# Lookup passes without accumulation, a summing pass for each pair of columns, and a count taken by TensorE

### What is the reference?

```python
edge_index = jnp.stack([src, dst])
x = _layernorm(x + L0(x, edge_index, ...))   # MLP of (x[dst], x[src]-x[dst]), mean by dst
x = _layernorm(x + L1(x, edge_index, edge_weight, W, b))
# L1: prop(v) = segment_sum(w_hat[:, None] * v[src], dst);  Tx1 = prop(x);  Tx2 = 2*prop(Tx1) - x
#     relu(x @ W[0] + Tx1 @ W[1] + Tx2 @ W[2] + b)
```

### Which lines change?

The compare writes its marks without accumulating. `d_delta` gets one more column, of ones in its first part and zeros in its second, so that the matmul's column 196 is the number of marked partitions. The product pass no longer accumulates. A copy takes the two counts of a unit from PSUM to `above`, and a new pass, `sum_places`, behind the unit's next compare, reduces the products of both columns to `below`. `hits` gets a second buffer, and a new semaphore, `v_sum`, orders its reuse.

```diff
-        d_delta = sb("d_delta", [P, 2, T], F16)
+        d_delta = sb("d_delta", [P, 2, T + 1], F16)
...
-        hits = sb("hits", [P, 2, T])
+        hits = sb("hits", [P, 2, 2, T])
...
-                        ins = pe.matmul(dq_ps[:, j * T:(j + 1) * T], leT[:, b, j * P:(j + 1) * P],
+                        ins = pe.matmul(dq_ps[:, j * (T + 1):(j + 1) * (T + 1)], leT[:, b, j * P:(j + 1) * P],
                                         d_delta[:, part, :], start=(part == 0), stop=(part == 1))
...
+            dve.memset(d_delta[:, 0, T:T + 1], 1.0)
+            dve.memset(d_delta[:, 1, T:T + 1], 0.0)
...
-                    ins = dve.tensor_scalar(le[:, b, j, :], d_first[:, :], src4[:, bass.ds(t, 1)], 0.0,
-                                            ALU.is_le, ALU.add, accum_out=above[:, bass.ds(t, 1)])
+                    ins = dve.tensor_scalar(le[:, b, j, :], d_first[:, :], src4[:, bass.ds(t, 1)], None, ALU.is_le)
                 ins.then_inc(v_le, 1)
 
-            def count(c, u):
-
-                U = c * UNITS + u
+            def count(c, u, s):
+
+                U, b = c * UNITS + u, (s + u) % 2
                 need(dve, t_dq, U + 1)
-                need(dve, v_cnt, U)
+                need(dve, v_sum, U - 1)
                 for j in range(2):
-                    t = c * C + (2 * u + j)
-                    ins = dve.scalar_tensor_tensor(out=hits[:, j, :], in0=dq_ps[:, j * T:(j + 1) * T],
-                                                   scalar=src4[:, bass.ds(t, 1)], in1=place[:, :], op0=ALU.is_equal,
-                                                   op1=ALU.mult, accum_out=below[:, bass.ds(t, 1)])
-                ins.then_inc(v_cnt, 1)
+                    dve.scalar_tensor_tensor(out=hits[:, b, j, :], in0=dq_ps[:, j * (T + 1):j * (T + 1) + T],
+                                             scalar=src4[:, bass.ds(c * C + (2 * u + j), 1)], in1=place[:, :],
+                                             op0=ALU.is_equal, op1=ALU.mult)
+                dve.tensor_copy(above[:, bass.ds(c * C + 2 * u, 2)],
+                                dq_ps[:, 0:2 * (T + 1)].rearrange("p (j t) -> p j t", j=2)[:, :, T]).then_inc(v_cnt, 1)
+
+            def sum_places(c, u, s):
+
+                U, b = c * UNITS + u, (s + u) % 2
+                need(dve, v_cnt, U + 1)
+                dve.tensor_reduce(below[:, bass.ds(c * C + 2 * u, 2)], hits[:, b, :, :], AX, ALU.add).then_inc(v_sum, 1)
...
             def look_A(c, u, s):
-                count(c, u)
+                count(c, u, s)
                 compare(c, u + 2, s)
+                sum_places(c, u, s)
...
-            need(dve, v_cnt, 2 * LOOPS * UNITS)
+            need(dve, v_sum, 2 * LOOPS * UNITS)
```

More of the change, by code:

```diff
@@ L282, in build @@
         v_cnt = sem("v_cnt")
+        v_sum = sem("v_sum")
         v_m = sem("v_m")
@@ L1077, in _ @@
             dve.memset(dst_up[:, :], -1).then_inc(v_pad, 1)
-            for q in (v_le, v_cnt, v_m, v_y, v_idx, v_di, v_y1, v_y2, v_dxc, v_dx1, v_dh, v_dxc2, v_od, v_z,
+            for q in (v_le, v_cnt, v_sum, v_m, v_y, v_idx, v_di, v_y1, v_y2, v_dxc, v_dx1, v_dh, v_dxc2, v_od, v_z,
                       v_fh, v_fxc, v_o, v_step, v_ss, v_dss, v_dss2, v_fss,
@@ L1121, in _ @@
             link(dve.tensor_tensor(d_diff[:, :], d_diff[:, :], last_up[:, :], ALU.subtract))
-            link(dve.tensor_scalar(d_delta[:, 0, :], d_diff[:, :], 0.25, None, ALU.mult))
-            dve.scalar_tensor_tensor(out=d_delta[:, 1, :], in0=d_diff[:, :], scalar=0.25, in1=d_delta[:, 0, :],
+            dve.memset(d_delta[:, 0, T:T + 1], 1.0)
+            dve.memset(d_delta[:, 1, T:T + 1], 0.0)
+            link(dve.tensor_scalar(d_delta[:, 0, 0:T], d_diff[:, :], 0.25, None, ALU.mult))
+            dve.scalar_tensor_tensor(out=d_delta[:, 1, 0:T], in0=d_diff[:, :], scalar=0.25, in1=d_delta[:, 0, 0:T],
                                      op0=ALU.mult, op1=ALU.subtract)
@@ L1220, in _ @@
             for u in range(UNITS):
-                count(0, u)
+                count(0, u, 0)
                 compare(0, u + 2, 0)
+                sum_places(0, u, 0)
             dve.wait_ge(s_wts, 16 * WT_DMAS)
```

### Where does the old version spend its time?

One profiled execution on the slowest core, in us unless ns is written; L12 is line 12 of the kernel. 1 busy time (PEld: TensorE's weight loads), 2 busy tenths in 40 slices (PEclk: granted clock), 3 DMA queues, 4 the chain that ended last, 5 costly groups with the idle time before them and its releaser, 6 DMA issues.

```text
span 1306.2 us, 11442 instructions
## 1 busy us (share of the span) xinstructions
PE 525.4 (40%) x2415; PEld 395.6 (30%) x2415; DVE 744.5 (57%) x1695; ACT 306.9 (23%) x580; POOL 953.3 (73%) x994
## 2 busy tenths in 40 slices
PE   1465554445555556233231312332220467455500
PEld 1243332223333233222221212222220466445500
DVE  6665444545544567777777766777665555433420
ACT  0142222222222222222222221222221222112100
POOL 6777777777777775477767775777777777777775
PEclk9997776777777776666656556666665555555555
DMA  1211111111111110122222221222211000000000
GB/s 30 52 14 20 13 20 20 20 20 20 20 20 20 20 20 22 48 85 87 87 86 80 87 57 46 74 73 73 73 44 43 14 12 12 11 11 11 11 11 8
DMA packets 44549, 48.88 MB, mean 37 GB/s; under 512 B 21097, under 2 KB 41200, under 8 KB 44528
## 3 DMA queue, kind: packets, MB, share of 16 engines
q0 software_dynamic: 31488, 15.74, 7.9%
q1 hardware_dynamic: 12880, 32.82, 7.0%
q10 hardware_dynamic: 160, 0.10, 0.0%
HBM read 26.52 MB, written 22.52 MB: 38 GB/s over the span
## 4 chain that ended last, share of the span: by engine, by line
POOL 59%; issue 23%; PE 5%; DMA 5%; DVE 5%; SPq 1%; ACT 1%; POOLq 0%; DVEq 0%; ACTq 0%
POOL x_ring L492 23%; POOL y_ring L492 23%; POOL out_dram L573 12%; DMA y_ring<-y_by_slot,si_ring 2%; PE bank L783 2%; DMA brow<-in_L_gnn_b_dram 2%; SPq L392 1%; PE bank L654 1%; DVE sc_in L1296 1%; PE bank L661 1%; PE bank L773 1%; DVE bank L1272 1%; DMA y_by_slot<-j_y,j_i 0%; DVE sc_out L1208 0%; PE bank L647 0%
## 5 line engine op out<-in xcount | busy, mean ns | idle before, releaser
L492 POOL DMA_INDIRECT y_ring<-y_by_slot,si_ring x392 | 370.1, 944 | 128.8 <-issue 126.4
L573 POOL DMA_INDIRECT out_dram<-o_ring,di_ring x196 | 192.6, 983 | 61.3 <-issue 60.4
L492 POOL DMA_INDIRECT x_ring<-in_x_dram,si_ring x196 | 193.2, 986 | 59.7 <-issue 59.4
L492 POOL DMA_INDIRECT x_ring<-in_x_dram,di_ring x196 | 191.9, 979 | 60.6 <-issue 60.3
L1195 DVE SCALAR_TENSOR_TENSOR hits<-bank,src,place 128x196 f32<-128x196 f32 x196 | 74.8, 419 | 209.7 <-PE bank L620 204.9
L737 PE MATMUL bank<-ident,x1d 128*128 128x128 f32 x196 | 43.4, 377 | 256.4 <-DVE x1d L1283 256.4
L737 PEld LDWEIGHTS bank<-ident,x1d 128*128 128x128 f32 x196 | 34.7, 200 | 259.8 <-issue 243.9
L783 PE MATMUL bank<-wf,ZT 128*128 128x32 f32 x392 | 87.9, 392 | 27.8 <-ACT ZT L1025 27.8
L783 PEld LDWEIGHTS bank<-wf,ZT 128*128 128x128 f32 x392 | 88.1, 332 | 33.3 <-ACT ZT L1025 33.3
L639 PE MATMUL bank<-ident,x_ring 128*128 128x128 f32 x98 | 26.8, 416 | 174.2 <-DMA x_ring<-in_x_dram,si_ring 165.0
L753 PEld LDWEIGHTS bank<-wd,x1T 128*128 128x128 f32 x392 | 79.9, 281 | 3.9
(11 more groups left out here) (264 smaller groups left out, 1278.5 us busy)
## 6 DMA issues: line engine op xcount, KB each, us to landing
xin<-in_x_dram SPq DMA_DIRECT2D x13, 960.0 KB
out_dram<-od SPq DMA_DIRECT2D x13, 960.0 KB
y_ring<-y_by_slot,si_ring POOLq DMA_INDIRECT x392
y_by_slot<-T SPq DMA_DIRECT2D x27, 224.0 KB, 2.0
x_ring<-in_x_dram,di_ring POOLq DMA_INDIRECT x196, 2.4
x_ring<-in_x_dram,si_ring POOLq DMA_INDIRECT x196, 2.4
out_dram<-o_ring,di_ring POOLq DMA_INDIRECT x196, 2.1
brow<-in_L_gnn_b_dram SPq DMA_DIRECT2D x1, 192.0 KB
```

What stands on the lines that cost most here:

```text
L492: nc.gpsimd.indirect_dma_start(out=ring, out_offset=None, in_=table, in_offset=bass.IndirectOffsetOnAxis(ap=idx[:, s, k:k + 1], axis=0)).t ...
L573: nc.gpsimd.indirect_dma_start(out=out[:, :], out_offset=bass.IndirectOffsetOnAxis(ap=di_ring[:, s, k:k + 1], axis=0), in_=o_ring[:, s, k, ...
```

### What were the times without the change?

| what | value |
|---|---|
| time, median of 3 runs | 1306.51 us (1302.88 to 1309.0) |
| the profiled execution: its own time, its span | 1307.98 us, 1306.2 us |
| busy: TensorE, VectorE, ScalarE, GpSimd | 525.4, 744.5, 306.9, 953.3 us |
| mean granted clock of TensorE | 0.647 |
| chain that ended last, by engine | POOL 59%, issue 23%, PE 5%, DMA 5%, DVE 5% |
| slots computed on VectorE; taken up by GpSimd | from 499.36 us; from 511.83 us |
| GpSimd's longest wait, between the first and second stage | 19.7 us |

### Faster or slower?

The kernel needs nearly the same time, 0.41% more.

| | before | after |
|---|---|---|
| time, median of 20 runs each | 1302.93 us (1300.89 to 1310.12) | 1310.16 us (1308.87 to 1312.2) |
| the profiled execution: time, span | 1307.98 us, 1306.2 us | 1311.16 us, 1309.0 us |
| busy: VectorE, GpSimd | 744.5, 953.3 us | 779.5, 957.0 us |
| first gather to the slots' copy on GpSimd (the first stage) | 505.8 us | 509.7 us |
| from there to the last scatter | 784.7 us | 784.0 us |

The ratio, of the means, is 1.0041, 95% interval 1.0029 to 1.0053: the changed kernel is slower by 0.4%. So the two traces differ by 2.8 us where the medians differ by 7.2.

What follows compares the result with a forecast made beforehand. The prediction took GpSimd's back-to-back indirect DMAs to bound the kernel, with added VectorE work in idle time. Only gather stretches, 16 us becoming 10 to 25, could move the end: 1309 us, range 1299 to 1320.

Steps and rivals of the forecast that it cites:

- GpSimd bounds the kernel: Whole kernel: GpSimd issues one indirect DMA after another from start to end; 196 first-stage gathers take 193.2 us busy.
- VectorE's work is beside it: First stage: 20 to 40 us more VectorE work over 98 pairs, all in idle time; VectorE waited 204.9 us for TensorE.
- a unit's passes ahead of the norm pass: First-stage lookup on VectorE: a pair of columns takes 1.2 us before and 1.4 to 1.6 us after.
- the reduction of 392 elements: New VectorE pass for each pair of columns: at most about 0.8 us, likely about 0.55.
- the end moves only by how long a gather takes: First-stage gathers: 0.94 us undisturbed, 1.39 us where one begins under an operation with two SBUF operands.
- the term that carries the sum: First-stage gathers: stretches of about 42 ns x 392 = 16 us in all may become 10 to 25.
- the compare without an accumulator may hold GpSimd a little: First-stage lookup: the unaccumulated compare on VectorE may hold GpSimd a little too; no size given.
- The way to the faster side: First stage: moved operations miss the gathers' beginnings, half the stretches vanish, time 1298 us; faster by over 0.5% given 0.14.
- The forecast of 1309 us: Whole kernel's time after the change, range 1299 to 1320; within 0.5% given 0.56, slower 0.30.

### Why the prediction came out right, and where it was short

The main cause of the measured outcome is that the changed lookup moves VectorE's two-operand passes against the beginnings of GpSimd's gathers. The first stage is 392 indirect gathers in a row on GpSimd. A gather that begins while VectorE is in an operation with two SBUF operands ends 0.75 to 0.82 us after that operation, instead of taking 0.94 us. In the traces the stretches over 0.94 us sum to 15.8 us before and 19.8 us after, and the first stage grew by 3.9 us, from 505.8 to 509.7 us; what follows it took 784.7 and 784.0 us. Over eight traces of five kernels the first stage is 489 to 490 us plus its stretches; four traces of the kernel before have 505.3 to 506.2 us of it, the one of the changed kernel 509.7 us. Sorted by pass, the scan and the product with `rcnt` went from 3.3 to 11.9 us of stretches.

Two experiments show it. With the loop's two-operand passes replaced by one-source passes, the kernel before took 1296.87 us and the changed one 1296.70 us, with first stages of 493.9 and 493.3 us: the difference between them is gone, though VectorE was busy for 254 and 285 us of the same 460 us. And with the summing pass moved behind the norm passes, which leaves the work as it is and starts the scan earlier against the gathers, the changed kernel's stretches fell from 19.8 to 15.2 us, its first stage from 509.7 to 505.1 us and its median from 1310.16 to 1307.34 us.

The page "SBUF — State Buffer" of the Trainium skill, section "Who interferes with whom", states that a VectorE instruction with two SBUF inputs contends with a GpSimd instruction that reads SBUF. The traces agree: 1.75 us for a gather under a scan, 0.94 us beside a pass of one source. The same section reports that `tensor_tensor` was not seen to stall a DMA, and infers why; for these indirect gathers the measurement decides against it, with 1.40 us for one that began under a `tensor_tensor`.

Point by point:

- That GpSimd bounds the kernel and that VectorE's work is beside it was right. VectorE's busy time rose by 35.0 us (20 to 40 were forecast), a unit's passes ahead of the norm pass take 1.59 us against 1.22 us (1.4 to 1.6 forecast), the reduction of 392 elements took 0.553 us (0.55 forecast), and in the runs with the two-operand passes replaced all this cost no time that they show.
- That the end moves only by how long a gather takes was right, and so was the term that carries the sum: the 16 us of stretches were to become 10 to 25, and became 19.8. The 16 us came from the mean of one half of the gathers, 42 ns over 944 ns, put down for all; the other half has 35 ns, which makes 15.1 us, and the timeline adds up to 15.8.
- That the compare without an accumulator may hold GpSimd a little was right in kind and small. Gathers that begin under it or just behind it took up to 0.08 us more, 1.0 us over the stage, and those beside the accumulating form at most 0.01 us. The same section of the Trainium skill names `tensor_scalar` without its accumulator output among the operations that can contend.
- The way to the faster side, that moved passes miss the gathers' beginnings, was the right mechanism with the other sign: the centring, weighting and residual passes did miss them (5.7 us of stretches before, 0.9 us after), but the scan and the product with `rcnt` met them earlier in their run (3.3 us before, 11.9 us after).
- What was mis-sized is the time to start from. The forecast of 1309 us is 2.5 us over the 1306.51 us of the three runs at hand; 20 runs put the median of before at 1302.93 us. So the base was 3.6 us too high and the step of 2.5 us too small against the 7.2 us between the medians, and that 1309 comes within 1.2 us of the measured 1310.16 us is partly luck: the two errors cancel.
- Of the 7.2 us the traces carry 3.9 us, in the first stage. The 20 runs of before lie in two groups, 11 near 1302.3 us and 9 near 1308.2 us; the 20 of the changed kernel lie in one, near 1310.3 us, which is 2.2 us over the upper group. No trace shows the remaining 3.3 us: the median of before lies in the lower group, and all four traces of that kernel are of runs above it. What makes the group, and whether the change removed it, stays open. Stretches alone need not make it: behind the first stage the eight traces took from 784.0 to 789.1 us, and the runs with one-source passes still spread over 7.5 us for the kernel before and 5.6 us for the changed one.

### What carries over to other kernels?

Where GpSimd issues indirect DMAs back to back, what VectorE does beside it is not free even when nobody waits for VectorE: count the passes that read two operands from SBUF, and look whether gathers begin under them. A change that only moves such passes by tenths of a microsecond can cost or give back some us, and its sign cannot be read from the amount of work. Passes of one source that also write an accumulator took the effect away (16.5 us of the changed kernel's 19.8). Beside passes with one operand in PSUM it was not seen either, but no run moved an operand there. One source alone is not enough: see the casts below. Before sizing a small change, see whether the runs of the kernel before fall into groups, and which one the trace is of.

### What did the runs show of the hardware?

Which pass it is matters little for the stretch, and its moment decides. What counts is that it is running when the gather begins. In the trace of the kernel before, the centring pass of 296.27 us began 0.05 us ahead of a gather, which took 1.39 us. Another time it began 0.02 us behind a gather's start, and that one took 0.94 us though they overlap:

```profile
117.71 0.94 POOL L492 DMA_INDIRECT x_ring<-in_x_dram,di_ring  x1 [0.30 <-issue]
117.73 0.64 DVE L1386 SCALAR_TENSOR_TENSOR X<-st,corr 128x448 f32 x1
```

In the traces before and after no two-operand pass of the loop that began 0.01 us or more behind a gather's start lengthened it. The edge is not sharp: ahead of the loop of the kernel before, a gather took 1.34 us though the first such pass began 0.06 us behind its start.

Some passes of one source hold a gather too. In the kernel before with one-source passes, a gather that began 0.04 us into the first of two casts from fp32 to bf16, ahead of the loop, took 1.52 us and ended 0.8 us after the second:

```profile
46.08 0.41 DVE L1235 CAST b_parts<-brow 1x512 bf16<-1x512 f32 x1
46.12 1.52 POOL L493 DMA_INDIRECT x_ring<-in_x_dram,di_ring  x1 [0.30 <-issue]
...
46.42 0.41 DVE L1236 CAST b_near<-brow 96x512 bf16<-96x512 f32 x1
```

Gathers also repeat their place against the chunk's passes: the scan of after met a gather's beginning in all 13 chunks in which it runs beside them, and lengthened it by 0.24 to 0.86 us each time, so a bad place is paid each time rather than averaged out. Beside the accumulating compare, and beside operations with one operand in PSUM, such as the lookup's product, no gather of the traces before and after was longer by more than 0.01 us.
